# The output of a graph layer moved from a tail behind the edge loop into the loop, one node tile in each iteration

### Which function is being tuned?

```python
h_s = s @ lin1_ws * a; h_v = einsum('nci,cd->ndi', v, lin1_wv) * a     # node features, projected
w = silu(edge_scalars @ fc_w1) @ fc_w2                                # weights of each edge
mid = products of w, h[edge_src] and edge_attr                        # messages
agg = segment_sum(mid, edge_dst, n)
pre = (node_features @ sc + agg @ lin2) * a                           # scales left out here
out = concat(silu(pre_s[:, :64]), sigmoid(pre_s[:, 64:96])[:, :, None] * pre_v)
x = layernorm(x + out)                                                # (x - mean) / sqrt(var + 1e-5)
```

### What does the change do?

Each iteration of the loop also makes the output of one whole node tile. ScalarE copies the tile's six accumulator blocks to a staging buffer, loads the tile's channels and its rows with their node attribute through its own DMA queue, makes the gate from the product that TensorE adds to the iteration, normalises, and stores the tile of the iteration before. VectorE makes the residual and the statistics between its multiplies, and the reciprocal root by a bit shift and three Newton steps, nine instructions of one column each. The sigmoid is written with Tanh, with the factor 0.5 in the output weights. The tile of an iteration is worked out on VectorE ahead of the loop: the first tile that later edges can still reach, at most 23; there are more iterations (58) than whole tiles (24), so that a tile can be made several times, and the last time counts. The last tile of 53 nodes stays behind the loop. SyncE's loop stays as it was; GpSimd does only gathers from the loop on.

```diff
+    unit_passes = math.ceil((n_nodes + 1) / WINDOW)
+    LIMIT = node_tiles - 1
+    max_passes = unit_passes + LIMIT
+    TILE_0 = max_passes
...
+    def first_tile_of(eng, v):
+        return eng.value_load(first_tile_i[0:1, bass.ds(v, 1)], min_val=0, max_val=TILE_0 + LIMIT)
+    def tile_of(eng, reg, first, j):
+        eng.reg_alu(reg, first + j, TILE_0, ALU.max)
+        eng.reg_alu(reg, reg, TILE_0 + LIMIT - 1, ALU.min)
+        eng.reg_add(reg, reg, -TILE_0)
+        return eng.snap(reg, min_val=0, max_val=LIMIT - 1)
...
-            for b in range(len(NORM_SPLIT) - 1):
-                pool.wait_ge(s_rstd, b + 1)
-                for i in range(NORM_SPLIT[b], min(NORM_SPLIT[b + 1], NORM_DVE)):
-                    normalise(nc.gpsimd, i).then_inc(s_norm, 1)
...
+            def stage_sums(it, tile):
+                act.wait_ge(s_added, it * 2 + 4)
+                act.wait_ge(s_fin, it + 1)
+                for acc, sets, c in ((acc_k, COMP, 0), (acc_c, 2, COMP)):
+                    last = nc.scalar.activation(
+                        acc_t[:, c * P:(c + sets) * P].rearrange("p (s n) -> p s n", n=P),
+                        acc[:, :].rearrange("p (s n) -> p s n", n=NN)[:, :, bass.ds(tile * P, P)], ACT.Copy)
+                last.then_inc(s_staged, 1)
+            def load_rows(it, tile):
+                act.wait_ge(s_fin, it + 1)
+                act.dma_start(xa_t[:, :], xa_d[:, bass.ds(tile * P, P)]).then_inc(s_xa_rows, 16)
+                act.wait_ge(s_yv, it + 1)
+                act.dma_start(rows_in[:, :], rows_d[bass.ds(tile * P, P), :]).then_inc(s_rows, 16)
+            def store_previous(it, previous, done):
+                tile = act.snap(previous, min_val=0, max_val=LIMIT - 1)
+                act.wait_ge(s_norm, it + 2)
+                act.dma_start(out_d[bass.ds(tile * P, P), :], normed[:, :]).then_inc(done, 16)
+            def gate_of(it):
+                act.wait_ge(s_fin, it + 2)
+                act.wait_ge(s_rows, it * 16 + 32)
+                act.wait_ge(s_yv, it + 1)
+                a = rows_in[:, FEAT:FEAT + 1]
+                nc.scalar.activation(gate_sb[:, :], out_ps[:, OUT_S:OUT_S + O_S], ACT.Tanh, scale=a)
+                nc.scalar.activation(out_sb[:, :], out_ps, ACT.Copy, scale=a).then_inc(s_gate, 1)
+            def normalise(it):
+                act.wait_ge(s_shift, it + 1)
+                act.wait_ge(s_out, it * 16 + 16)
+                nc.scalar.activation(normed[:, :], summed[:, :], ACT.Identity, bias=shift[:, :], scale=rstd[:, :])\
+                  .then_inc(s_norm, 1)
             act.wait_ge(s_ctl, 1)
-            n_it = act.value_load(passes_i[0:1, pairs:pairs + 1], min_val=pairs, max_val=pairs * max_passes)
-            with act.Fori(0, n_it) as it:
-                silu(it + 1, 0, False)
...
+            with act.register("scalar_iteration") as reg, act.register("scalar_tile") as tile_reg, \
+                    act.register("scalar_previous_tile") as previous_reg:
+                act.reg_mov(reg, 0)
+                act.reg_mov(previous_reg, 0)
+                with act.Fori(0, pairs) as v:
+                    n = passes_of(act, v)
+                    first = first_tile_of(act, v)
+                    with act.Fori(0, n) as j:
+                        it = counted(act, reg)
+                        silu(it + 1, 0, False)
+                        tile = tile_of(act, tile_reg, first, j)
+                        stage_sums(it, tile)
+                        load_rows(it, tile)
+                        silu(it + 1, 1, False)
+                        gate_of(it)
+                        for u in (0, 1):
+                            act.wait_ge(s_agg, it * NG + (2 * NG - 1 + u))
+                            act.wait_ge(s_turned, it * 2 + (u + 1))
+                            nc.scalar.activation(sums_sb[:, u, :], sums_ps[u][:, 0:SUMS], ACT.Copy)\
+                              .then_inc(s_copied[u], 1)
+                        normalise(it)
+                        store_previous(it, previous_reg, s_out)
+                        act.reg_mov(previous_reg, tile_reg)
+                        act.reg_add(reg, reg, 1)
+                it = counted(act, reg)
+                act.wait_ge(s_fin, it + 2)
+                act.wait_ge(s_last_rows, 16)
+                nc.scalar.activation(last_gate[0:last_rows, :], last_out_ps[0:last_rows, OUT_S:OUT_S + O_S], ACT.Tanh,
+                                     scale=last_in[0:last_rows, FEAT:FEAT + 1]).then_inc(s_gate, 1)
+                normalise(it)
+                store_previous(it, previous_reg, s_final_out)
...
+            low = unit_rows[:, 0:n_units].rearrange("p (v u) -> p v u", u=2)
+            link(nc.vector.tensor_tensor(reach[0][:, 0:pairs], low[:, :, 0], low[:, :, 1], ALU.min))
+            steps = [1 << k for k in range(6)]
+            assert sum(steps) >= pairs and steps[-1] <= PAD
+            for k, d in enumerate(steps):
+                a, b = reach[k % 2], reach[(k + 1) % 2]
+                link(nc.vector.tensor_tensor(b[:, 0:pairs], a[:, 0:pairs], a[:, d:d + pairs], ALU.min))
+            link(nc.vector.tensor_copy(reach_i[0][:, :], reach[0][:, 0:pairs]))
...
+            def gate_rows(it):
+                dve.wait_ge(s_gate, it + 1)
+                nc.vector.scalar_tensor_tensor(out=gated[:, 0:S_CH], in0=gate_sb[:, 0:S_CH], scalar=1.0,
+                                               in1=out_sb[:, OUT_S:OUT_S + S_CH], op0=ALU.add, op1=ALU.mult)
+                nc.vector.scalar_tensor_tensor(
+                    out=gated[:, S_CH:].rearrange("p (d k) -> p k d", k=3),
+                    in0=gate_sb[:, S_CH:].rearrange("p (k d) -> p k d", k=1).to_broadcast([P, 3, V_CH]), scalar=1.0,
+                    in1=out_sb[:, OUT_V[0]:O_ALL].rearrange("p (k d) -> p k d", k=3), op0=ALU.add, op1=ALU.mult)\
+                  .then_inc(s_gated, 1)
+                dve.wait_ge(s_gated, it + 1)
+                dve.wait_ge(s_rows, it * 16 + 16)
+                dve.wait_ge(s_norm, it + 1)
+                nc.vector.tensor_tensor(summed[:, :], gated[:, :], rows_in[:, 0:FEAT], ALU.add).then_inc(s_yv, 1)
+            def statistics(it):
+                dve.wait_ge(s_yv, it + 1)
+                nc.vector.bn_stats(bn[:, :], summed[:, :]).then_inc(s_stats, 1)
+            def aggregate():
+                nc.vector.bn_aggr(moments[:, :], bn[:, :]).then_inc(s_mom, 1)
+            def newton_step(k, r, moments):
+                half, root, t = half_var[0:r, :], rstd[0:r, :], newton[0:r, :]
+                if k == 0:
+                    return nc.vector.tensor_scalar(half, moments[0:r, 1:2], 1e-5, 0.5, ALU.add, ALU.mult)
+                if k == 1:
+                    return nc.vector.tensor_scalar(t.bitcast(I32), half.bitcast(I32), 1, None, ALU.logical_shift_right)
+                if k == 2:
+                    return nc.vector.tensor_scalar(root.bitcast(I32), t.bitcast(I32), -1.0, float(RSQRT_START),
+                                                   ALU.mult, ALU.add)
+                if k % 2 == 1:
+                    return nc.vector.scalar_tensor_tensor(out=t, in0=root, scalar=half, in1=root, op0=ALU.mult,
+                                                          op1=ALU.mult)
+                return nc.vector.scalar_tensor_tensor(out=root, in0=t, scalar=1.5, in1=root, op0=ALU.subtract,
+                                                      op1=ALU.mult)
+            def rsqrt(it, a, b):
+                for k in range(a, b):
+                    if k == 0:
+                        dve.wait_ge(s_mom, it + 1)
+                    else:
+                        dve.wait_ge(s_newton, it * NEWTON_OPS + k)
+                    newton_step(k, P, moments).then_inc(s_newton, 1)
+            def shift_of(it):
+                dve.wait_ge(s_newton, (it + 1) * NEWTON_OPS)
+                nc.vector.scalar_tensor_tensor(out=shift[:, :], in0=moments[:, 0:1], scalar=-1.0, in1=rstd[:, :],
+                                               op0=ALU.mult, op1=ALU.mult).then_inc(s_shift, 1)
...
                         multiply(it, 3)
                         add_sums(it, 1, at_node(1))
                         move_window(v, 1, j)
+                        gate_rows(it)
                         multiply(it, 4)
+                        statistics(it)
+                        dve.wait_ge(s_stats, it + 1)
                         multiply(it, 5)
+                        aggregate()
                         r = rel[:, bass.ds(v * SLOTS, SLOTS)]
                         nc.vector.tensor_scalar(r, r, -float(WINDOW), None, ALU.add).then_inc(s_rel, 1)
+                        rsqrt(it, 0, 3)
                         multiply(it, 6)
+                        rsqrt(it, 3, 6)
                         multiply(it, 7)
+                        rsqrt(it, 6, NEWTON_OPS)
+                        shift_of(it)
...
+                gate_rows(it)
                 add_sums(it, 0, at_node(0))
```

(166 more changed lines are left out.)

71 lines of the change are left out of this document (11 added, 60 removed).

### What does the profiler show before the change?

The page is one execution under the profiler, slowest core; times in us unless marked ns, Lnnn a source line. Parts: engine busy times, 40 slices in busy tenths (PEclk is TensorE's granted clock), DMA queues, the critical chain, the costliest instruction groups (busy, mean ns, idle before and its releaser), DMA issues.

```text
span 1111.7 us, 32384 instructions
## 1 busy us (share of the span) xinstructions
PE 892.8 (80%) x10130; PEld 559.4 (50%) x10130; DVE 731.7 (66%) x1959; ACT 140.6 (13%) x314; POOL 801.7 (72%) x843
## 2 busy tenths in 40 slices
PE   8787788877878888887887778777887888778894
PEld 7354444544545444444554445444544554445594
DVE  5667666676666666666676666666666666666574
ACT  6110111101001110111011101110110111011122
POOL 5777777777777777777777777777777777777423
PEclk9889998999899998989989998998999889998997
DMA  8333334333343333334333333334334333333402
GB/s 248 84 84 99 97 86 103 83 101 85 98 101 85 101 84 100 96 87 101 85 101 84 99 100 83 100 83 100 87 98 102 83 101 84 99 99 85 113 8 72
DMA packets 109733, 105.31 MB, mean 95 GB/s; under 512 B 58002, under 2 KB 88252, under 8 KB 109724
## 3 DMA queue, kind: packets, MB, share of 16 engines
q0 software_dynamic: 38880, 66.14, 23.7%
q1 hardware_dynamic: 67164, 36.12, 12.6%
q10 hardware_dynamic: 3680, 2.94, 0.9%
HBM read 101.07 MB, written 4.05 MB: 95 GB/s over the span
## 4 chain that ended last, share of the span: by engine, by line
POOL 43%; issue 38%; DMA 6%; POOLq 4%; PE 4%; DVE 2%; DVEq 0%; ACT 0%; SPq 0%; ACTq 0%
POOL arena L384 42%; DMA arena<-h_table,index 5%; PE bank L845 3%; POOLq L248 2%; DVE arena L578 1%; POOL arena L269 1%; POOLq L377 1%; POOLq L392 1%; DMA index<-src_dram 0%; PE bank L735 0%; DMA acc_k<-xb_dram 0%; PE bank L737 0%; DVE arena L569 0%; POOLq L369 0%; POOLq L252 0%
## 5 line engine op out<-in xcount | busy, mean ns | idle before, releaser
L384 POOL DMA_INDIRECT arena<-h_table,index x812 | 772.5, 951 | 259.7 <-issue 240.4
L778 PE MATMUL bank<-arena,selector 128*32 128x160 f32 (+2 forms) x6496 | 380.5, 339 | 163.2 <-DVE arena L578 162.0
L778 PEld LDWEIGHTS bank<-arena,selector 128*32 128x32 f32 x6496 | 237.9, 112 | 259.0 <-DVE arena L578 224.9
L569 DVE TENSOR_TENSOR arena<-bank,arena 128x256 f32<-128x256 f32 x464 | 181.1, 390 | 258.7 <-DMA arena<-h_table,index 229.1
L578 DVE TENSOR_TENSOR arena<-bank,arena 128x288 f32<-128x288 f32 x812 | 334.5, 448 | 0.0
L758 PE MATMUL bank<-weights,hidden 64*128 64x224 f32 x1632 | 239.3, 410 | 0.0
L758 PEld LDWEIGHTS bank<-weights,hidden 64*128 64x128 f32 x1632 | 150.7, 204 | 132.4 <-issue 110.0
L748 PE MATMUL bank<-edges,weights 128*128 128x512 f32 x236 | 149.1, 719 | 37.8 <-DMA edges<-edges_dram 35.4
L440 ACT ACTIVATE hidden<-bank 128x512 f32<-128x512 f32 x118 | 64.2, 544 | 681.3 <-PE bank L748 681.3
L608 DVE TENSOR_TENSOR selector<-arena,attr 128x1024 f32<-128x1024 f32 x116 | 126.8, 1093 | 24.7 <-DVE arena L595 18.7
L595 DVE TENSOR_TENSOR arena<-iota,rel 128x256 f32<-128x256 f32 x116 | 44.9, 387 | 56.8 <-issue 56.8
(11 more groups left out here) (62 smaller groups left out, 210.8 us busy)
## 6 DMA issues: line engine op xcount, KB each, us to landing
edges<-edges_dram SPq DMA_DIRECT2D x59, 256.0 KB, 2.8
arena<-h_table,index POOLq DMA_INDIRECT x812, 2.7
edges<-edges_dram SPq DMA_DIRECT2D x59, 192.0 KB
index<-src_dram SPq DMA_DIRECT2D x177, 2.0 KB
attr<-attr_dram SPq DMA_DIRECT2D x60, 28.0 KB
arena<-x_dram SPq DMA_DIRECT2D x1, 1120.0 KB, 6.1
index<-src_dram SPq DMA_DIRECT2D x59, 1.0 KB
h_table<-arena ACTq DMA_DIRECT2D x1, 880.0 KB, 5.0
```

The costliest lines, as they stand in the source:

```text
L384: pool.indirect_dma_start(out=gathered[0:rows, j, :], out_offset=None, in_=table, in_offset=bass.IndirectOffsetOnAxis(ap=index[g // 2][0:r ...
L569: nc.vector.tensor_tensor(products[:, g, 0:n, AT_ES:].rearrange("p t (a c) -> p t a c", a=2)[:, :, :, 0:S_CH], wv[:, :, 0:2 * S_CH].rearra ...
L778: last = nc.tensor.matmul(sums_ps[ab][c * WINDOW:(c + 1) * WINDOW, to:to + count * length], selector[:, j * P + c * WINDOW:j * P + (c + 1) ...
```

### How fast was the old version?

| | before |
|---|---|
| time, median of 3 runs | 1113.28 us (1112.62 to 1113.36) |
| time of the profiled execution | 1113.45 us |
| span of the profile | 1111.7 us |
| mean granted TensorE clock | 0.924 |
| busy: TensorE, VectorE, ScalarE, GpSimd | 892.8, 731.7, 140.6, 801.7 us |
| chain that ended last, by engine | GpSimd 43%, issue 38%, DMA 6%, GpSimd's sequencer 4%, TensorE 4% |

### Faster or slower?

Change in run time: -1.3%.

The changed kernel takes 1098.75 us (median of 4 runs, 1098.55 to 1099.92) against 1113.14 us for the kernel before in the same comparison (4 runs, 1112.62 to 1113.36). The ratio is 0.9874, with a 95% interval of 0.9856 to 0.9891. The kernel is faster by 14 us, where 41 us were forecast, and the time lies 0.75 us above the stated range.

A forecast was written before the change was run, and what follows sets the result against it. The prediction took GpSimd's gathers to bound the loop, at 17.5 us an iteration. From 1113 us it took 50 us of tail and added 9 us for the ring: 1072 us, between 1060 and 1098.

The forecast's parts named there:

- the tail: Work behind the loop, 65 us: about 15 us was to remain, so about 50 us would go.
- GpSimd loses nothing: In the loop: the added work costs GpSimd no time; its gathers stay at 951 ns, 1.25 us each with issue.
- nothing delays GpSimd: Kernel before, loop: 14 gathers of 1.25 us make 17.5 us an iteration, with no delay from elsewhere.
- the added work of TensorE and VectorE fits into their idle time: Per iteration: TensorE gains about 2 us against 3.4 us idle, VectorE 3.4 us against 5.8 us idle.
- The ring from one accumulation to the next: Loop chain through staging, channel load, product, sums and transposes: 17 to 18 us; allowance 0.15 us an iteration, 9 us in all.
- The set-up is hidden: Ahead of the loop: about 5 us of added steps stay hidden, since the first gather waits for the table until 25.38 us.
- The strongest way to a slower kernel: The ring or a stretching VectorE: at 18.6 us an iteration, 58 iterations give back 64 us, 1127 us; slower 0.11.

### Why was the prediction wrong in size and right in direction?

The main cause of the measured outcome: the change takes 48.0 us off the tail, and 33.0 us come back because gathers (GpSimd's indirect DMAs) start while VectorE runs instructions with both inputs in SBUF, and then wait for their end. With one operand of the longest of these instructions, the one-hots and the selectors, in PSUM the same kernel takes 1069.0 us instead of 1098.75, and its mean gather 947 ns instead of 992.

- The step that failed is "GpSimd loses nothing". The forecast took the gather's 951 ns for a constant and looked only at whether GpSimd waits for others. It does not: ahead of each gather of the changed loop stand the same 0.30 us (0.32 us at most). But the gather itself depends on what VectorE runs when it starts. The kernel before mostly hid this, since its longest such instruction, the first selector of an iteration (1.22 us), lay just between two gather starts 1.25 us apart. With the change it came to begin 0.36 to 0.94 us behind a gather's start, and in each of 58 iterations a gather then started in it. Which part of the change moved it there stays open. The forecast's reading that nothing delays GpSimd was not quite right for the kernel before either: its gathers that started in such an instruction took 4.7 us in all beyond 0.95 us each, 27 of them over 1.0 us, and the sign could be seen in its trace:

```profile
510.55 0.96 DVE L608 TENSOR_TENSOR selector<-arena,attr 128x768 f32<-128x768 f32 x1
...
511.25 1.08 POOL L384 DMA_INDIRECT arena<-h_table,index  x1 [0.30 <-issue]
```

- That the added work of TensorE and VectorE fits into their idle time was right as far as it goes. VectorE's busy time in the loop rose by 137 us, 2.4 us an iteration, where 3.4 us were forecast with the waits between its steps; TensorE's rose by 93 us, 1.6 us an iteration against 2. VectorE's waits for gathered rows ahead of its multiplies fell from 229.1 us (the row below, of the kernel before) to 52.3 us. Neither engine became the limit, since no gap between two gathers grew. Idle time is free only for the amount of work, not for where the work stands: in the kernel before, 0.75 us of added VectorE work an iteration cost 26 us, and 1.41 us cost nothing that could be measured.

```profile
L569 DVE TENSOR_TENSOR arena<-bank,arena 128x256 f32<-128x256 f32 x464 | 181.1, 390 | 258.7 <-DMA arena<-h_table,index 229.1
```

- The ring from one accumulation to the next, through staging, channel load, product and transposes, got 9 us of allowance and did not bind: GpSimd waited no longer ahead of any gather. With the operands in PSUM the gathers ran from first to last in 1018.9 us, no longer than before the change (1019.6 us), though three of them then waited 0.56 to 2.69 us.
- The tail was sized nearly right: 18.8 us of it remain behind the last gather, where 15 us were put, so 48 us go instead of 50.
- The set-up is hidden, as forecast: the first gather starts at 25.33 us, before at 25.38 us.
- The strongest way to a slower kernel was named as a longer iteration, which is what came, at 18.1 us instead of 17.6 (1052.55 and 1019.57 us over 58), by a mechanism the forecast did not have. With the operands in PSUM the kernel took 1069.0 us, near the 1072 us forecast, but that is in part luck: the 9 us for the ring did not come, and the tail gave back 46 us there instead of 50.

That both instructions compete for a port of SBUF is the Trainium skill's account ("SBUF — State Buffer", "Who interferes with whom"). No run here shows a port; the runs show that the place of one operand, PSUM or SBUF, decides whether the gather waits.

### What carries over to other kernels?

When GpSimd's gathers set the pace, check each long VectorE instruction for two SBUF inputs and for where it begins within the period of the gathers; work added in VectorE's idle time can move it. Either keep such an instruction between two gather starts or read one of its operands from PSUM, which made the place irrelevant here. An instruction whose mean duration changes though its work does not is the first row to follow up, ahead of any wait.

### What did the runs show of the hardware that was not expected?

- A gather that starts inside a one-hot or selector instruction with both inputs in SBUF ends 0.81 to 0.83 us behind that instruction's end. This holds for all 536 such gathers of over 1.0 us in the five kernels that have both inputs there. Up to about 0.14 us of remaining VectorE time cost nothing; a gather takes 0.95 us anyway.
- A gather already running when such an instruction begins loses nothing, and the instruction takes its usual time (1.22 to 1.23 us in all 58 iterations of the changed kernel). A gather that starts within about 0.04 us of the instruction's beginning also keeps its 0.95 us, and then the instruction is up to 0.08 us longer (1.25 to 1.30 us instead of 1.22 in the kernel before with two reductions added).
- The Trainium skill ("SBUF — State Buffer", "Who interferes with whom") infers that `tensor_tensor` leaves the writing of DMA descriptors alone. Here an indirect DMA, which takes its indices from SBUF, was held by it: the longest took 1.74 us instead of 0.95 in the changed kernel. Whether the reading of the indices or the writing of descriptors was held, no run here shows.
- Adding work can be free at one size and dear at half of it: the kernel before, at 1114.51 us, took 1140.46 us with one added VectorE reduction an iteration, and 1114.5 us with two.
